# Routing of a two-of-eight expert layer: logits with experts as rows, sums over tiles in doubling steps, three of four token marks on GpSimd

## The diff under test

The logits are computed with the eight experts as rows, 512 tokens a matmul, copied out of PSUM by ScalarE and turned back by TensorE. Of the sums over tiles, the one by a 2048-wide product with a triangular mask and a reduction becomes four doubling steps on a 128-wide tile. Three of the four products that mark tokens run on GpSimd, beside VectorE's `place_of`.

```diff
             def pool(self, eng):
+                eng.wait_ge(self.constants_landed, 16)
+                eng.wait_ge(self.found, 1)
+                self.mark_tokens(eng, 1, 0)
+                self.mark_tokens(eng, 1, 1)
+                self.mark_tokens(eng, 0, 1).then_inc(self.spread, 1)
                 eng.wait_ge(self.placed, 1)
...
+            def mark_tokens(self, eng, c, half):
+                mine, at = slice(c * NT, (c + 1) * NT), E * E + NT * NT + NT + self.K + P + half * NT
+                number = self.constants[:, at:at + NT].unsqueeze(2).to_broadcast([P, NT, self.BLOCKS])
+                return eng.tensor_tensor(self.token_of[:, mine, half, :], self.block_of[:, mine, :], number, ALU.mult)
...
-                for t in range(NT):
+                def score(b):
+                    if b >= 2:
+                        eng.wait_ge(self.logits_copied, b - 1)
                     for k in range(KH):
-                        last = eng.matmul(PS[:, 7, t * E:(t + 1) * E], self.turned[:, k, t * P:(t + 1) * P],
-                                          self.weights["router"][:, k, :], start=(k == 0), stop=(k == KH - 1))
-                last.then_inc(self.routed, 1)
+                        last = eng.matmul(PS[0:E, 2 + b % 2, :], self.weights["router"][:, k, :],
+                                          self.turned[:, k, b * QB:(b + 1) * QB], start=(k == 0), stop=(k == KH - 1))
+                    last.then_inc(self.scored, 1)
+                def turn_logits(b):
+                    eng.wait_ge(self.logits_copied, b + 1)
+                    for s in range(SPB):
+                        t = SPB * b + s
+                        last = eng.transpose(PS[:, 7, t * E:(t + 1) * E], self.logits[b % 2][0:E, s * P:(s + 1) * P],
+                                             identity[0:E, 0:E])
+                    last.then_inc(self.routed, 1)
+                score(0)
+                for b in range(1, NB):
+                    score(b)
+                    turn_logits(b - 1)
+                turn_logits(NB - 1)
...
-                eng.wait_ge(self.spread, 1)
+                eng.wait_ge(self.spread, 2)
...
             def act(self, eng):
                 self.turn.act(eng)
+                for b in range(NB):
+                    eng.wait_ge(self.scored, b + 1)
+                    if b >= 2:
+                        eng.wait_ge(self.routed, b - 1)
+                    eng.activation(self.logits[b % 2][0:E, :], PS[0:E, 2 + b % 2, :],
+                                   ACT.Copy).then_inc(self.logits_copied, 1)
...
-                link(eng.tensor_reduce(rows_in, counts, AX_X, ALU.add))
-                link(eng.tensor_tensor(tiles, by_tile, tile_before.unsqueeze(1).to_broadcast([P, E, NT, NT]), ALU.mult))
-                link(eng.tensor_reduce(shifted.rearrange("p t e -> p e t"), tiles, AX_X, ALU.add))
+                sums, other = powers, shifted
+                for step in (1, 2, 4, 8):
+                    eng.tensor_copy(other[:, 0:step], sums[:, 0:step])
+                    link(eng.tensor_tensor(other[:, step:NT], sums[:, step:NT], sums[:, 0:NT - step], ALU.add))
+                    sums, other = other, sums
+                link(eng.tensor_copy(rows_in, sums[:, NT - 1]))
+                link(eng.tensor_tensor(shifted.rearrange("p t e -> p (t e)"), powers.rearrange("p t e -> p (t e)"),
+                                       PS[:, 6, P:2 * P], ALU.subtract))
...
-                link(eng.tensor_scalar(self.places, self.places, float(P), None, ALU.mult))
+                eng.tensor_scalar(self.places, self.places, float(P), None, ALU.mult).then_inc(self.found, 1)
+                eng.wait_ge(self.found, 1)
                 eng.tensor_tensor(self.place_of, place_number.unsqueeze(1).to_broadcast([P, choices, P]),
                                   self.places.unsqueeze(2).to_broadcast([P, choices, P]), ALU.is_equal)
-                for c in range(2):
-                    for i, number in enumerate((token_high, token_low)):
-                        mine = slice(c * NT, (c + 1) * NT)
-                        last = eng.tensor_tensor(self.token_of[:, mine, i, :], self.block_of[:, mine, :],
-                                                 number.unsqueeze(2).to_broadcast([P, NT, n]), ALU.mult)
-                last.then_inc(self.spread, 1)
+                self.mark_tokens(eng, 0, 0).then_inc(self.spread, 1)
```

More of the change, by code:

```diff
@@ L1345, in __init__ @@
                 self.counting = self.hidden_turned[0][:, 0:2, :]
+                self.logits = [self.hidden_turned[0][:, 2:6, :].rearrange("p f c -> p (f c)"),
+                               self.hidden_turned[1][:, 0:4, :].rearrange("p f c -> p (f c)")]
                 self.constants_landed = sem("moe_constants_landed")
@@ L1349, in __init__ @@
                 self.routed = sem("moe_routed")
+                self.scored = sem("moe_scored")
+                self.logits_copied = sem("moe_logits_copied")
                 self.chain = sem("moe_chain")
@@ L1357, in __init__ @@
                 self.spread = sem("moe_spread")
+                self.found = sem("moe_found")
                 self.listed = sem("moe_listed")
@@ L1586, in dve @@
                 tile_before = consts[1].rearrange("p (t u) -> p t u", t=NT)
-                tile_rows, block_number, place_number, token_high, token_low = consts[2:]
+                tile_rows, block_number, place_number = consts[2:5]
                 def over_experts(x):
                     return x.unsqueeze(2).to_broadcast([P, NT, E])
-                eng.wait_ge(self.routed, 1)
+                eng.wait_ge(self.routed, NB)
                 link(eng.tensor_reduce(total, logits, AX_X, ALU.max))
@@ L1616, in dve @@
                 eng.wait_ge(self.counted, 1)
-                counts = PS[:, 6, P:2 * P].rearrange("p (t e) -> p e t", t=NT)
                 link(eng.tensor_copy(powers.rearrange("p t e -> p (t e)"), PS[:, 6, P:2 * P]))
-                link(eng.tensor_reduce(rows_in, counts, AX_X, ALU.add))
-                tiles = self.grid.rearrange("p (e t u) -> p e t u", e=E, t=NT)
-                by_tile = powers.rearrange("p t e -> p e t").unsqueeze(2).to_broadcast([P, E, NT, NT])
-                link(eng.tensor_tensor(tiles, by_tile, tile_before.unsqueeze(1).to_broadcast([P, E, NT, NT]), ALU.mult))
-                link(eng.tensor_reduce(shifted.rearrange("p t e -> p e t"), tiles, AX_X, ALU.add))
+                sums, other = powers, shifted
[3 more added lines that the diff above has]
+                    sums, other = other, sums
+                assert sums is powers
+                link(eng.tensor_copy(rows_in, sums[:, NT - 1]))
+                link(eng.tensor_tensor(shifted.rearrange("p t e -> p (t e)"), powers.rearrange("p t e -> p (t e)"),
+                                       PS[:, 6, P:2 * P], ALU.subtract))
                 filled = self.grid[:, 0:E * NT].rearrange("p (e t) -> p e t", e=E)
```

## The computation

```python
logits = xf @ w_router                       # 2048 x 256 by 256 x 8
probs = softmax(logits, axis=-1)
topw, topi = top_k(probs, 2)
topw = topw / sum(topw, axis=-1)
combine = sum(one_hot(topi, 8) * topw[..., None], axis=1)
g = silu(einsum('td,xdh->txh', xf, wg))      # hidden 704
u = einsum('td,xdh->txh', xf, wu)
eo = einsum('txh,xhd->txd', g * u, wd)
out = einsum('txd,tx->td', eo, combine)
```

## The kernel as it stood

| what | measured |
|---|---|
| time, median of 3 runs | 2953.81 us (2952.31 to 2954.2) |
| the profiled execution | 2961.43 us, its span 2959.7 us |
| mean granted TensorE clock over the span | 0.944 of full speed |
| stage `Experts` begins turning (L183) | 1276.86 us into the span |
| TensorE f32 matmul 128x512 elsewhere (L247, 272 of them) | 127.6 us busy in all, mean 611 ns of one, longest 1222 ns |
| ScalarE copy of 128x512 f32 from PSUM in this stage (L192) | 0.69 us |
| GpSimd product 128x512, f32 in and bf16 out (L351) | mean 1158 ns |
| bytes moved from 1270 to 1345 us | 20.24 MB |
| issue of the last weight load ends | 1325.99 us |

### One profiled run, no edit

How to read it: one execution, slowest core, us unless ns; L and a number is a source line. 1 busy time by engine, 2 the same in 40 slices (tenths; PEclk the granted TensorE clock), 3 DMA queues, 4 the chain that set the end, 5 groups by cost and what they waited for, 6 DMA issues and landing times. The chain is left out here.

```text
span 2959.7 us, 84196 instructions
## 1 busy us (share of the span) xinstructions
PE 2717.6 (92%) x35982; PEld 1472.3 (50%) x35983; DVE 2033.1 (69%) x3869; ACT 1690.8 (57%) x3631; POOL 384.6 (13%) x535
## 2 busy tenths in 40 slices
PE   7899999997989999948999948899999999999987
PEld 4344555554534455435666523345544654644455
DVE  3599999983489988262222247799899799797133
ACT  2267778887236777811111121567777877878722
POOL 1300000003520111101222121100000000000120
PEclk8889999998989999969999977899999999999999
DMA  4510101001340330071000154400400220000100
GB/s 158 161 35 14 41 19 41 13 3 53 136 112 8 60 54 14 6 261 34 28 28 27 27 141 157 71 8 8 64 21 8 34 45 13 8 3 3 41 8 21
DMA packets 129929, 146.98 MB, mean 50 GB/s; under 512 B 15873, under 2 KB 109003, under 8 KB 129326
## 3 DMA queue, kind: packets, MB, share of 16 engines
q1 hardware_dynamic: 125790, 131.56, 17.2%
q0 software_dynamic: 3792, 10.36, 1.1%
HBM read 96.38 MB, written 44.90 MB: 48 GB/s over the span
## 5 line engine op out<-in xcount | busy, mean ns | idle before, releaser
L994 DVE TENSOR_REDUCE arena<-PS 128x1 f32<-128x512 f32 (+5 forms) x2976 | 1661.8, 629 | 131.2 <-PE PS L873 122.8
L967 ACT ACTIVATE arena<-PS 128x512 f32<-128x512 f32 (+4 forms) x2944 | 1427.3, 609 | 456.6 <-PE PS L873 445.9
L873 PE MATMUL PS<-arena 99*32 99x512 bf16 (+9 forms) x25216 | 1460.7, 358 | 43.6 <-issue 18.1
L873 PEld LDWEIGHTS PS<-arena 96*32 96x32 bf16 (+1 forms) x25216 | 735.5, 97 | 906.3 <-issue 220.1
L932 PE MATMUL PS<-arena 128*32 128x512 f32 (+4 forms) x5888 | 749.5, 568 | 4.5 <-POOL arena L1081 3.0
L932 PEld LDWEIGHTS PS<-arena 128*32 128x32 f32 (+1 forms) x5888 | 199.7, 111 | 81.8 <-POOL arena L1081 6.0
L1536 ACT ACTIVATE arena<-PS 128x352 f32<-128x352 f32 x78 | 36.2, 464 | 334.5 <-PE PS L1479 334.5
L1479 PE MATMUL PS<-arena 128*128 x624 | 203.0, 469 | 2.5 <-DVE arena L1686 2.5
L1694 DVE TENSOR_TENSOR arena<-PS,arena 128x352 f32<-128x352 f32 x78 | 40.9, 525 | 201.1 <-ACT arena L1536 201.1
L1081 POOL TENSOR_SCALAR_AFFINE_SELECT arena<-arena 128x512 f32<-128x512 f32 x128 | 81.1, 636 | 632.3 <-ACT arena L967 630.7
L1065 POOL CAST arena<-arena 128x16 bf16<-128x16 f32 x48 | 9.5, 197 | 1169.3 <-DVE arena L1009 1166.9
(11 more groups left out here) (154 smaller groups left out, 1503.1 us busy)
## 6 DMA issues: line engine op xcount, KB each, us to landing
arena<-q_parts SPq DMA_DIRECT2D x288, 64.0 KB, 2.4
arena<-k_parts_ctx SPq DMA_DIRECT2D x48, 200.1 KB, 6.8
q_parts<-arena SPq DMA_DIRECT2D x24, 384.0 KB, 3.2
arena<-k_parts_own SPq DMA_DIRECT2D x36, 256.0 KB, 7.4
v_own<-arena SPq DMA_DIRECT2D x32, 256.0 KB, 2.9
arena<-v_own SPq DMA_DIRECT2D x8, 1024.0 KB
v_ctx<-arena SPq DMA_DIRECT2D x24, 256.0 KB, 2.9
arena<-v_ctx SPq DMA_DIRECT2D x8, 768.0 KB
```

The source lines that it names most:

```text
L873: last = eng.matmul(dst[r:end], lhs[:, r:end], rhs, start=start, stop=stop)
L967: eng.activation(self.probs[count % self.DEEP][0:r, j, q0:QB], PS[0:r, bank, q0:QB], ACT.Exp, scale=SCALE).then_inc(self.probs_ready, 1)
L994: eng.tensor_reduce(self.peaks[n % 2][:, G * s + j:G * s + j + heads, c], PS[:, bank, 0:self.width(self.pieces[n % NB][k])].rearrange("p ( ...
```

## On the chip

Run time stayed within half a per cent, up by 0.27%.

The changed kernel takes 2964.44 us (median of 12 runs, 2954.45 to 2968.89) against 2954.15 us (12 runs, 2951.29 to 2960.95) for the kernel before: a ratio of 1.0027, with an interval of 1.0017 to 1.0037. It is slower by 5 to 11 us. The profiled execution took 2965.71 us, its span 2963.6 us, at a mean granted clock of 0.945.

What follows compares the result with a forecast made beforehand. The expert-weight load was taken to bound the loop's start, so some 5 us saved in routing (4 + 2.2 - 1) left about 0.7: 2953.81 to 2953.1 us, range 2949.5 to 2956, within 0.2% at 0.86.

Steps and rivals of the forecast that it cites:

- What bounds the start of the block loop: Start of block loop: expert-weight load holds it until about 1335.5 us, so it begins at most 0.8 us sooner.
- The terms of the routing: Routing ahead of the block loop: 4 and 2.2 us saved, 1 us lost; lists placed some 5 us earlier.
- The sums over tiles: Routing: 2048-wide product and reductions, some 6.4 us, go; short operations of about 2.4 us come; 4 us saved.
- The logits: Router matmuls, 11.44 us before: sixteen 512-wide ones cost 7.5 to about 13.6 us, plus 1.3 us; say 1 us lost.
- The marks: Token marks in the routing: four took 2.96 us on VectorE; one stays, three go to GpSimd; 2.2 us saved.
- the overlap: Three marks on GpSimd, at 1.4 us each, fit beside the 4.4 us of VectorE's place_of.
- The step that failed: Whole kernel: the earlier loop start carries straight into the total, 2953.81 less about 0.7 us; no change behind it counted.

## Afterwards

### Why the prediction was wrong, and where it was right

**What bounds the start of the block loop.** The prediction said that the load of the expert weights, and not the routing, holds the loop, and that 5 us won in the routing would come down to at most 0.8 us. That held: the lists were placed 5.4 us earlier, the loop began 0.78 us earlier, and TensorE's wait there is now put down to the last weight load. That it came so near to 0.8 was in part luck. Counted from the start of the stage, the last weights had landed at 58.86 us before and block 0's rows at 59.18, so the rows were the last wait by only 0.32 us; after the change the weights landed at 58.56 us, and over all eight traces at 58.0 to 59.3 us.

**The terms of the routing.** Their sum came out, 5.2 us forecast and 5.4 measured, but by luck: the single terms missed both ways. The sums over tiles were to save 4 us and saved 4.5 (6.5 us before, 2.0 after). The logits were to cost 1 us more; they cost 2.5 less (11.5 us before, 9.0 from the first matmul to the start of the next reduction). The forecast lay between a price at the mean rate elsewhere and one at the half clock, about 0.85 us for each 512-wide instruction; but TensorE's granted clock was 0.95 on the mean from 1284 to 1295.6 us (full until 1294.3), where it was 0.62 before, and such an instruction took 0.43 us. In all four traces with the new logits the stretch of full clock at this point is 13.7 to 17.1 us long, in the four with the old ones 3.4 to 6.8 us.

The marks were to save 2.2 us and lost 1.1. The step that was wrong here is the overlap: three marks on GpSimd, 4.2 us, were to fit beside VectorE's comparison `place_of`. The shortest, median and longest of GpSimd's three, in ns, and VectorE's one:

```profile
L1442 POOL TENSOR_TENSOR arena<-XN,arena x3: 1221/1786/5397, 1312.4 to 1319.5; 128x624 bf16<-128x624 bf16 x3
L1442 DVE TENSOR_TENSOR arena<-XN,arena x1: 1834/1834/1834, 1316.6 to 1316.6; 128x624 bf16<-128x624 bf16 x1
```

The first on GpSimd, begun with `place_of`, took 5.40 us and ended 1.1 us after it; the last, with VectorE idle, took 1.22 us. So hardly any of the marks ran beside `place_of`: from its end to the last mark 4.0 us passed, where four marks on VectorE alone had taken 2.96. The Trainium skill's "GPSIMD Engine Reference", section "Engine selection", calls GpSimd about twice as slow as VectorE for elementwise work with two inputs. The trace agrees roughly: 1.22 us with VectorE idle, where a mark on VectorE had taken 0.74.

**The step that failed.** The prediction took the sum to be complete with the start of the loop: the time before "less about 0.7", with the code behind it put at no change. That code is unchanged, but it moved. The routing has four more VectorE instructions ahead of the loop, and at the new place one copy in each pass of the loop starts 0.118 us later behind TensorE's product, 0.624 us in place of 0.506. From the start of the stage to that of the next it took 475.83 us in place of 473.37, although the loop began 0.78 us earlier.

**Why so short a lag is not hidden.** In the loop, VectorE's copy of a block's result releases GpSimd's store, whose gather of later rows is issued 1.99 us after the copy and lands 2.8 us after that (the median of the loop's gathers). TensorE's next reading of an expert's number begins 4.79 to 4.83 us after such a copy, by the medians of the eight traces, with the lag or without (single passes 4.64 to 5.54). That this ring is what hands the lag on was read from these distances and not tried by itself. That the lag does reach the loop's length was measured: the 18 longer lags add up to 2.4 us in each of the four kernels that have them, and from the first copy to the last their loops take 354.9 to 356.0 us, those of the four kernels without 352.0 to 352.9.

**The main cause** of the loss that the traces show, about 2.5 us, is this place of VectorE's loop in its program. With four instructions that do nothing put into the kernel before, the lag appears, the stage takes 475.6 us in place of 473.4, and the ratio is 1.0017 (1.0002 to 1.0031). In the changed kernel, with four of its VectorE instructions moved behind the loop, the lag is gone, the stage takes 472.3 us and the ratio is 1.0003 (0.9991 to 1.0016); with twelve idle instructions added instead, 471.5 us and 1.0005 (0.9990 to 1.0021). The earlier lists are not the cause, since the two changed kernels without the lag place them just as early, and neither is TensorE's program, which is 64 instructions shorter: padded back to its length, the changed kernel kept the lag and a ratio of 1.0017 (1.0002 to 1.0033), and the kernel before with TensorE's program shifted had no lag and a ratio of 1.0006 (0.9990 to 1.0021). It is the stage that separates the kernels cleanly, 475.6 to 476.2 us in all four with the lag and 471.5 to 473.4 us in all four without; the ratios go the same way, but their intervals overlap.

**What is not accounted for.** Over the four kernels with the lag the traces put 2.2 to 2.9 us on the stage, while the first comparison measured 5 to 11 us (1.0027). The three kernels with the lag that were measured later have ratios of 1.0017 to 1.0020, about 5 us, and the three without it 1.0003 to 1.0006, about 1 to 2 us; between the two sorts lie 3 to 5 us, nearer to what the traces show. The two changed kernels without the lag had a higher mean granted clock over their runs (0.9473 and 0.9475) than the kernel before beside them (0.9459 and 0.9451), so part of their return may be the clock.

The rest of the first figure stays open. In the profiles the attention behind the experts is 2.4 us longer in the changed kernel, but between 1.9 us shorter and 1.8 us longer in the others, and its length goes with the clock that was granted over it: 1042.1 us at 0.968, 1046.4 us at 0.964 in the changed kernel, the other six in between. The code ahead of the stage, the same in all eight kernels, took 1266 to 1278 us. The prediction's range was also too narrow for this spread: single runs of the kernel before lay between 2947.6 and 2969.7 us. Of the changed kernel's twelve runs, three of the four at a granted clock of 0.948 to 0.949 took 2954 to 2957 us, and the eight at 0.945 to 0.946 took 2963 to 2969 us.

### What to carry to other kernels

Ask of each engine's work ahead of a hot loop not only what it costs but how many instructions it adds, because that moves the loop; here a lag of 0.118 us in each of 18 passes outweighed the 0.8 us by which the loop began earlier. When a loop that no one touched becomes longer, compare in the two traces the time from a releaser to the instruction it releases: a lag that is the same to a few nanoseconds in every pass points to the program and not to the data. A few idle waits on one engine, ahead of the loop and where that engine waits anyway, test it and may cure it. And before a chain is shortened, see what else its consumer waits for: here the load of the weights left 0.8 of the 5.4 us of better routing. Work that is moved to a second engine to run beside the first should be looked at one instruction at a time: a mean of 2.78 us over the three marks on GpSimd hid 5.40, 1.79 and 1.22 us, and with them that the overlap had failed.

### What the runs showed of the hardware

VectorE's lag at the bad place occurs where a register instruction stands ahead of the copy: that instruction starts 0.088 us before the copy at the good places and 0.206 us at the bad one (0.45 us in the first pass). Measured were the old place (three kernels, all good), 4 instructions later (four kernels, all bad) and 16 later (one kernel, good). Why the one place is bad, and how often such a place comes, stays open. It is no refill by DMA: from 1360 to 1700 us, over most of the loop, the instruction queues moved two packets in the kernel before and two in the changed one.

The Trainium skill's "Runtime: NRT & Kernel Launch", section "Instruction fetch mechanics", says that the engines stream their programs in blocks of 256 instructions, that crossing a block is mostly hidden, and that a taken branch to a target outside the current two blocks costs a fetch. For TensorE the runs do not contradict it: shifts of 64 and 192 instructions changed the stage by 0.4 and -0.1 us and left VectorE's lag as it was. For VectorE a shift of 4 instructions brought the lag, with those two packets in 340 us; no run here shows a fetch behind it.

GpSimd's and VectorE's two-input products held each other up over the marks. GpSimd's first product of 128x624 elements took 5.40 us beside VectorE's `place_of` comparison, its last one 1.22 us with VectorE idle. VectorE's product took 1.83 us beside GpSimd's instead of 0.74 us alone. The long `place_of` comparison was not slowed (4.42 us, and 4.43 before). From the end of `place_of` on, the four marks took 4.0 us, about what they would take one after the other (an estimate from these figures: 3 x 1.22 + 0.74 = 4.4 us).
